# Six of eight images ahead of the edge gathers, two beside them, and a histogram over every 32nd edge

### What does this kernel compute?

```python
x = relu(sum over 32 paths of relu(bn3(conv1x1(relu(bn2(conv3x3(relu(bn1(x @ w1))))))))  + x)
t = _to_tokens(x)                                    # 8*56*56 = 25088 tokens of 64
t = t + _L1_attn_ref(_ln_t(t), ...)                  # 8 heads of 8, 7x7 window inside each image (3136 tokens)
t = t + _L1_ffn_ref(_ln_t(t), ...)

# _L1_ffn_ref: a graph attention over edges gives the gates of 4 experts, the best 2 are mixed
h = (x_flat @ W_gat).reshape(M, HEADS, NUM_EXPERTS)
src = jnp.concatenate([edge_index[0], loops]); dst = jnp.concatenate([edge_index[1], loops])
e = leaky_relu((h * att_src).sum(-1)[src] + (h * att_dst).sum(-1)[dst], 0.2)
ee = jnp.exp(e - segment_max(e, dst)[dst])
alpha = ee / (segment_sum(ee, dst)[dst] + 1e-16)
agg = segment_sum(h[src] * alpha[:, :, None], dst) + b_gat
scores = layernorm(agg).reshape(M, HEADS, NUM_EXPERTS).mean(1)
topk_s, topk_i = top_k(scores, 2); w = softmax(topk_s)
out = sum over e of g_e * (gelu(x @ W1[e] + b1[e]) @ W2[e] + b2[e])
```

### What was edited?

The program is now two stages and the finish. The first stage holds the convolution of images 0 to 5, attention strips 0 to 73, and the table of the first 16384 tokens, the only ones that edges name. In the second stage GpSimd gathers the rows of four chunks, issues the 128 scatters and gathers the other twelve chunks, while the other engines do the convolution of images 6 and 7, strips 74 to 111, three scans, the table of the last 8704 tokens, and then the FFN beside the scans. The histogram takes only the last edge of each group of 32 (64 columns in place of 2048); 128 indirect gathers of 32 keys each, issued during the first attention part, then settle each node's place inside its group. The second product of the FFN gives channels by tokens, with its bias added on ScalarE, and the finish turns it back on TensorE. The value windows of attention are written out once into a DRAM buffer by ten DMAs an image, so that a strip loads them with one DMA, and attention no longer issues DMAs from GpSimd.

```diff
--- before.py
+++ after.py
+GROUP = 32
+GROUPS_ALL = EDGES // GROUP
+HOT = 16
 AHEAD = 4
+EARLY = 6
+EARLY_STRIPS = 74
+ZEROS = 2048
+SCANS_FIRST = 3
+EXPS_AFTER = tuple(4 * (c - 3) for c in range(15)) + (49,)
...
-SORT_SLOTS = (5, 6, 7, 8, 9, 10, 11, 12, 13)
+SORT_SLOTS = (4, 5, 6, 7, 8, 9, 10, 11, 12, 13, 14)
-SORT_FIRST = 44
+SORT_FIRST = 20
...
+            def widen(n):
+                last = n * TILES + TILES - 1
+                for g in range(last - 2, last + 1):
+                    sp.wait_ge(qkv_stored[g % 3], 64 * (g // 3 + 1))
+                rows = vpad_dram[image0 + n]
+                for kx in range(WIN):
+                    sp.dma_start(vwin_dram[image0 + n, :, kx],
+                                 bass.AP(rows.tensor, rows.offset + kx * C, [[PW * C, PH], [QCOLS * C, BLOCKS], [1, C]])).then_inc(widened, 16)
...
+    def digits(self, dve):
+        done = self.link = Link(dve, self.done_sem)
+        lasts = self.dst[:].rearrange("p (g k) -> p g k", k=GROUP)[:, :, GROUP - 1]
+        dve.wait_ge(self.key_in, 64)
+        dve.tensor_copy(self.psI, self.iota[:]).then_inc(self.iota_set, 1)
+        done(dve.tensor_scalar(self.dst[:], self.key[:], SRC_BITS, NODES - 1, ALU.logical_shift_right, ALU.bitwise_and))
+        done(dve.tensor_scalar(self.group[:], lasts, 127, None, ALU.bitwise_and))
+        done(dve.tensor_copy(self.digit[:, 0, :], self.group[:]))
+        done(dve.tensor_scalar(self.group[:], lasts, 7, None, ALU.logical_shift_right))
+        done(dve.tensor_copy(self.digit[:, 1, :], self.group[:]))
+        dve.wait_ge(self.iota_set, 1)
+        for g in range(self.COLS // HOT):
+            for d in range(2):
+                m = dve.tensor_tensor(self.hot[d][:, g * HOT:(g + 1) * HOT, :], self.psI.unsqueeze(1).to_broadcast([128, HOT, 128]),
+                                      self.digit[:, d, g * HOT:(g + 1) * HOT].unsqueeze(2).to_broadcast([128, HOT, 128]), ALU.is_equal)
+        m.then_inc(self.hot_ready, 1)
+    def count(self, pe):
+        pe.wait_ge(self.hot_ready, 1)
+        for c in range(self.COLS):
+            m = pe.matmul(self.psC, self.hot[1][:, c, :], self.hot[0][:, c, :], start=c == 0, stop=c == self.COLS - 1)
+        m.then_inc(self.counted, 1)
+        pe.wait_ge(self.totals, 1)
+        pe.matmul(self.psB, self.before[:], self.base[:], start=True, stop=True).then_inc(self.based, 1)
+        pe.wait_ge(self.grouped, 1)
...
+    def gather_keys(self, pool):
+        rows = self.key_dram.rearrange("p (g k) -> (p g) k", k=GROUP).bitcast(I32)
+        pool.wait_ge(self.grouped, 1)
+        for t in range(128):
+            pool.indirect_dma_start(out=self.keys[:, t, :], out_offset=None, in_=rows,
+                                    in_offset=bass.IndirectOffsetOnAxis(ap=self.group_ix[:, t:t + 1], axis=0)).then_inc(self.keys_in, 16)
+        pool.wait_ge(self.keys_in, 16 * 128)
...
+    def gathers(self, pool, table_dram, adst_dram, b_dram):
+        keep = self.keep
+        pool.indirect_dma_start(out=keep.b_first[:], out_offset=None, in_=adst_dram,
+                                in_offset=bass.IndirectOffsetOnAxis(ap=keep.first_ix[:, 0:1], axis=0)).then_inc(self.b_gathered, 16)
+        for c in range(NFC):
+            if c == AHEAD:
+                for t in range(128):
+                    pool.indirect_dma_start(out=b_dram, out_offset=bass.IndirectOffsetOnAxis(ap=keep.posi[:, 1, t:t + 1], axis=0),
+                                            in_=keep.node_dst[:, t, :], in_offset=None,
+                                            bounds_check=EDGES - 1, oob_is_err=False).then_inc(self.b_placed, 16)
+            s = c % AHEAD
+            pool.wait_ge(self.edge_in[s], (c // AHEAD + 1) * 16)
+            for f in range(FC):
+                pool.indirect_dma_start(out=self.row[s][:, f, :], out_offset=None, in_=table_dram[0:NODES],
+                                        in_offset=bass.IndirectOffsetOnAxis(ap=keep.edge[s][:, 0, f:f + 1].bitcast(I32), axis=0)
+                                        ).then_inc(self.rows_in[s], 16)
+    def open(self, sp, b_dram):
+        sp.wait_ge(self.b_gathered, 16)
+        sp.wait_ge(self.b_placed, 16 * 128)
+        sp.dma_start(b_dram.rearrange("(p x) h -> p x h", p=128)[:, 0, :], self.keep.b_first[:]).then_inc(self.b_started, 16)
+        sp.wait_ge(self.b_started, 16)
+        b_view = b_dram.rearrange("(p k f) h -> k p f h", p=128, f=FC)
+        for par in range(2):
+            sp.dma_start(self.bsrc[par][:], b_view[par]).then_inc(self.b_in[par], 16)
+    def out(self, sp, c, b_dram, edge_dram, state_dram):
+        b_view = b_dram.rearrange("(p k f) h -> k p f h", p=128, f=FC)
+        state_view = state_dram.rearrange("(p k f) c -> k p f c", p=128, f=FC)
+        sp.wait_ge(self.scanned, c + 1)
+        sp.dma_start(state_view[c], self.state[c % 2][:]).then_inc(self.state_out[c % 2], 16)
+        if c + AHEAD < NFC:
+            sp.dma_start(self.keep.edge[c % AHEAD][:], edge_dram[c + AHEAD]).then_inc(self.edge_in[c % AHEAD], 16)
+        if c + 2 < NFC:
+            sp.dma_start(self.bsrc[c % 2][:], b_view[c + 2]).then_inc(self.b_in[c % 2], 16)
...
+            for t in range(TILES_Z):
+                gelus(t)
+                if t > 0:
+                    outputs(t - 1)
+                for c in range(SCANS_FIRST, NFC):
+                    if EXPS_AFTER[c] == t:
+                        edge.exps(act, c)
+            outputs(TILES_Z - 1)
+            for c in range(SCANS_FIRST, NFC):
+                if EXPS_AFTER[c] >= TILES_Z:
+                    edge.exps(act, c)
+            for par in range(2):
...
-    conv_phase(nc, io, t1, q, kpad, vpad, ordered)
-    attention_phase(nc, io, t1, q, kpad, vpad, t2)
-    with ExitStack() as ctx:
-        index = Index(nc, ctx, ctx, ordered, digit, edge, first, ends)
-        table_phase(nc, io, range(N), t2, z, table, adst, index=index)
-    edge_phase(nc, io, z, table, adst, digit, edge, node, first, b, state, y)
-    finish_phase(nc, io, state, node, first, ends, table, adst, y, t2, out)
+    y = dram("y", [EXPERTS * C, TOKENS])
+    with ExitStack() as lasting:
+        soft = lambda name: lasting.enter_context(nc.semaphore(name))
+        with ExitStack() as whole:
+            conv_weights, keep = ConvWeights(nc, whole), Keep(nc, whole)
+            edge_in = [soft(f"e_edge_in{i}") for i in range(AHEAD)]
+            with ExitStack() as ctx:
+                stage = Semaphores(nc, ctx)
+                with nc.Block() as block:
+                    conv_part(nc, block, stage, conv_weights, io, 0, EARLY, True, t1, q, kpad, vpad, vwin, ordered, b)
+                clear(nc, stage.all)
+            with ExitStack() as ctx:
+                stage = Semaphores(nc, ctx)
+                index = Index(nc, ctx, stage, soft, keep, io, ordered, edge_rows, node, first, ends)
+                with nc.Block() as block:
+                    attention_part(nc, block, stage, io, 0, EARLY_STRIPS, t1, q, kpad, vwin, t2, index=index)
+                with nc.Block() as block:
+                    table_part(nc, block, stage, conv_weights, keep, io, 0, NODES // 128, True, t2, z, table, adst, index=index, edge_in=edge_in)
+                clear(nc, stage.all)
+            with ExitStack() as ctx:
+                stage = Semaphores(nc, ctx)
+                edge = Edge(nc, ctx, stage, soft, keep)
+                edge.edge_in = edge_in
+                conv_over, attention_over, table_over = stage("conv_over"), stage("attention_over"), stage("table_over")
+                with nc.Block() as block:
+                    @block.gpsimd
+                    def _(pool):
+                        edge.gathers(pool, table, adst, b)
+                    conv_part(nc, block, stage, conv_weights, io, EARLY, IMAGES - EARLY, False, t1, q, kpad, vpad, vwin, ordered, b, over=conv_over)
+                    attention_part(nc, block, stage, io, EARLY_STRIPS, IMAGES * STRIPS, t1, q, kpad, vwin, t2, begin=conv_over, over=attention_over)
+                    edge.tiles(nc, ctx)
+                    @block.sync
+                    def _(sp):
+                        sp.wait_ge(attention_over, 1)
+                        edge.open(sp, b)
+                        for c in range(SCANS_FIRST):
+                            edge.out(sp, c, b, edge_rows, state)
+                    @block.vector
+                    def _(dve):
+                        dve.wait_ge(attention_over, 1)
+                        edge.start(dve)
+                        for c in range(SCANS_FIRST):
+                            edge.scans(dve, c)
+                    @block.scalar
+                    def _(act):
+                        act.wait_ge(attention_over, 1)
+                        for c in range(SCANS_FIRST):
+                            edge.exps(act, c)
+                    @block.tensor
+                    def _(pe):
+                        pe.wait_ge(attention_over, 1)
```

(278 more changed lines are left out.)

1910 lines of the change are left out of this document (845 added, 1065 removed).

### What did one profiled run look like?

One profiled execution on the slowest core, in us unless ns is written; L12 is line 12 of the kernel. 1 busy time (PEld: TensorE's weight loads), 2 busy tenths in 40 slices (PEclk: granted clock), 3 DMA queues, 4 the chain that ended last, 5 costly groups with the idle time before them and its releaser, 6 DMA issues. The chain is left out here.

```text
span 6624.5 us, 60648 instructions
## 1 busy us (share of the span) xinstructions
PE 3002.6 (45%) x16592; PEld 2109.7 (32%) x16592; DVE 3002.1 (45%) x4301; ACT 1456.9 (22%) x5679; POOL 2970.5 (45%) x3274
## 2 busy tenths in 40 slices
PE   2888888869999760000444241311313130130620
PEld 1445455458888650000233120200202120120410
DVE  5888888649999731010899120110101011010358
ACT  0334343348888510000000010000000000010110
POOL 1000000026667537777000657575675757667045
PEclk9788888769999855555555555555555555555555
DMA  6566556646666450000000011110111111011143
GB/s 141 87 95 96 94 94 95 95 75 102 101 104 103 87 146 8 8 7 8 3 3 3 10 37 25 34 28 14 45 15 34 25 34 28 14 45 15 58 166 118
DMA packets 583690, 381.06 MB, mean 58 GB/s; under 512 B 404996, under 2 KB 524852, under 8 KB 577748
## 3 DMA queue, kind: packets, MB, share of 16 engines
q1 hardware_dynamic: 384376, 216.58, 14.6%
q10 hardware_dynamic: 89403, 109.89, 9.4%
q0 software_dynamic: 109728, 52.69, 6.7%
HBM read 232.80 MB, written 145.29 MB: 57 GB/s over the span
## 5 line engine op out<-in xcount | busy, mean ns | idle before, releaser
L1569 POOL DMA_INDIRECT e_row<-scratch_table,e_edge x2048 | 2014.2, 983 | 989.2 <-issue 680.8
L1750 PE MATMUL f_psY<-f_w,f_hid 128*128 128x64 f32 x1568 | 363.0, 425 | 1657.4 <-ACT f_hid L1701 1292.2
L1633 DVE TENSOR_TENSOR f_y<-f_psY,f_b 128x1024 f32<-128x1024 f32 x49 | 59.8, 1219 | 2298.5 <-DMA scratch_t<-t 1711.2
L1750 PEld LDWEIGHTS f_psY<-f_w,f_hid 128*128 128x128 f32 x1568 | 342.5, 330 | 1753.4 <-ACT f_hid L1701 1371.8
L1608 DVE TENSOR_TENSOR i_hot<-f_psH,i_digit 128x1024 bf16<-128x1024 f32 x512 | 582.3, 1211 | 640.0 <-DMA scratch_parts<-h2p 356.8
L1701 ACT ACTIVATE f_hid<-f_psH,f_b 128x512 f32<-128x512 f32 x196 | 131.4, 687 | 2933.9 <-PE f_psH L1745 1351.7
L1733 PE MATMUL f_psH<-i_hot 128*128 128x128 bf16 x2048 | 264.8, 310 | 958.3 <-DVE i_hot L1608 761.2
L964 POOL MEMSET a_wproj<- 128x128 f32 x1 | 0.2, 210 | 1367.4 <-POOLq L161 1367.4
L1077 ACT ACTIVATE prob<-psS,low 128x100 f32<-128x100 f32 x1568 | 514.1, 373 | 61.9 <-DVE low L1110 61.9
L1733 PEld LDWEIGHTS f_psH<-i_hot 128*128 128x128 bf16 x2048 | 197.3, 140 | 1025.7 <-DVE i_hot L1608 825.7
L472 PE MATMUL psH<-h,c_w 128*128 128x448 f32 x1008 | 511.5, 595 | 3.8 <-ACT h L584 2.0
(11 more groups left out here) (281 smaller groups left out, 5329.9 us busy)
## 6 DMA issues: line engine op xcount, KB each, us to landing
stack<-scratch_parts ACTq DMA_DIRECT2D x504, 112.0 KB
e_row<-scratch_table,e_edge POOLq DMA_INDIRECT x2048
scratch_y<-f_y ACTq DMA_DIRECT2D x49, 512.0 KB
scratch_state<-e_state SPq DMA_DIRECT2D x16, 1536.0 KB, 6.0
g_y<-scratch_y SPq DMA_DIRECT2D x24, 1024.0 KB
val<-scratch_vpad SPq DMA_DIRECT2D x672, 35.0 KB
scratch_parts<-h2p ACTq DMA_DIRECT2D x56, 336.0 KB, 3.3
keys<-scratch_kpad SPq DMA_DIRECT2D x112, 155.0 KB
```

Of the source, the lines that this page charges most:

```text
L1569: pool.indirect_dma_start(out=row[s][:, f, :], out_offset=None, in_=table_dram, in_offset=bass.IndirectOffsetOnAxis(ap=edge[s][:, 0, f:f + ...
L1750: m = pe.matmul(psY[par][:, j, e * C:(e + 1) * C], hid[e][:, j * 128:(j + 1) * 128], w2[:, e, :], start=True, stop=True)
```

### What were the times without the change?

| | before |
|---|---|
| median of 3 runs | 5607.36 us |
| runs | 5578.9, 5607.36, 5610.69 us |
| span of the profiled execution | 6624.5 us |
| PE busy | 3002.6 us (45%) |
| DVE busy | 3002.1 us (45%) |
| ACT busy | 1456.9 us (22%) |
| POOL busy | 2970.5 us (45%) |
| DMA | 381.06 MB, mean 58 GB/s |

### Faster or slower?

The edit saved 6.8% of the run time.

The changed kernel takes 5217.7 us (median of 4 runs, 5214.92 to 5221.61) against 5602.75 us (5578.9 to 5610.69): a ratio of 0.9316, with an interval of 0.9296 to 0.9335, or 385 us less. The forecast was 5170 us.

The account below looks back on a forecast made before the run. The phases were taken to run in series, with GpSimd's gathers pacing the edge phase. Savings of 620, 270, 250 and 45 us against costs of 680 and 70 us gave -435 us, so 5170 us, range 4980 to 5420.

Parts of the forecast that it names:

- the finish: Last phase, after the edge phase: about 400 us, and equal before and after the change.
- That GpSimd paces the edge stage: Edge phase: GpSimd's gathers set the pace, about 1.33 us for a gather with its issue when unprofiled.
- the crawl beside the gathers: Edge phase before: TensorE records come one per gather and the histogram ends at 3666 us; taken for an effect of profiling.
- The rival: Second stage: the crawl is real unprofiled, adding about 600 us, time near 5770 us; slower by over 1% had chance 0.06.
- The histogram against the four chunks of gathers: Edge phase: 620 us of histogram leave the path, 680 us of four chunks' gathers that it hid come onto it.
- such a loss: Second stage: a milder loss, gathers slowed by the convolution's DMA traffic at a share of 0.60; no size given.
- A wait of chunk 4 for the first scan, 70 us: Second stage: chunk 4 waits for the first scan, putting about 70 us on the path.
- That two images and 38 strips fit beside the stream: Second stage: they need about 700 us and fit under 640 gathers and scatters, 850 us.
- Two images' convolution off the path, 270 us: First stage: two images' convolution leaves the path, 330 us less the sort packed into 42 tiles, about 270 us.
- Attention and table, 295 us: First stage: 38 strips at 8.2 less index work save 250 us, a third of the table 45 us.
- the new index work: Attention: 60 us of added work, set against the 312 us that 38 strips save.
- The sum: Whole kernel: -620 - 270 - 250 - 45 + 680 + 70 = -435 us, giving 5170 us.

### Why was the prediction right, and which of its terms were not?

**The main cause.** The kernel's end is set by when GpSimd can begin its 2048 gathers and 128 scatters, since from then on they run almost without a pause. The change lets them begin after six images, 74 strips and the rows of 16384 tokens: at 2013.1 us in place of 2459.2 us, which is 446 us earlier. The stream itself got 51 us longer (2899.3 us from its first to its last gather, against 2848.1 us), and what follows the last gather stayed (301 and 305 us). That is -446 + 51 - 4 = -399 us, the difference of the two spans 5213.7 and 5612.4 us; the medians differ by 385 us. The prediction put the finish at about 400 us and took it as equal; it is shorter than that, as the 305 us hold all of it, and near equal. With one wait added that holds the gathers back until the second attention part is over, and nothing else changed, the kernel took 5960.67 us in place of 5217.7 us. So the overlap is worth 743 us. Without it the new layout would be 350 us slower than the kernel before (5610.81 us beside that run).

**That GpSimd paces the edge stage: right.** The prediction put a gather with its issue at 1.33 us. In an undisturbed profile of the kernel before, the 2848.1 us of its stream, less 166 us of scatters, make 1.310 us each. With 768 gathers left out of the last twelve chunks the changed kernel took 4229.27 us, 1.287 us less for each. The Trainium skill, GPSIMD Engine Reference, Key points, says that GpSimd is the only option for indirect DMAs; this kernel issues every one of them there, and no run here tried another engine. The profile shows a gather as 944 ns in the median, and over the first 512 the next begins 1.27 to 1.35 us after it on average. The Trainium skill, Perfetto Trace Analysis, Per-instruction lifecycle: what the profiler-reported window actually captures, advises timing GpSimd by the spacing of starts. The run with gathers left out agrees: its 1.287 us lie near the spacing and well above 944 ns.

**That the crawl beside the gathers would not be there without the profiler: right, for a wrong reason.** The profile that the prediction read had about one TensorE record to a gather (272 against 294), a histogram that ended at 3672 us, and 308.5 us of waits for edge loads. The prediction took this for an effect of profiling. It was one disturbed execution: profiled again, the same kernel spans 5612.4 us, its 512 compares run back to back from 2463.9 to 3042.0 us, and the waits for edge loads are 32.8 us. None of the 19 recorded times of that kernel, 5578.9 to 5619.03 us, shows the crawl, and what disturbed the one execution stays open. The clue was in the page: a profiled span 1017 us above the median. The rival, that the crawl is real and would make the changed kernel slower at 5770 us, fell with it.

**The histogram against the four chunks of gathers: a step that failed.** The prediction took 620 us of histogram off the path and put 680 us of gathers on it, a loss of 60 us. But in the kernel before both began together, so only the longer of the two was ever on the path, and that was the gathers: they gave way to the scatters at 3112 us, and the places that the histogram yields were ready 64 us earlier, at 3048 us. The kernel before with 7/8 of its histogram left out took 5612.16 us against 5610.81 us, ratio 0.9998. In this place the change gained and lost nothing, but for what the work beside the stream costs it: the first 512 gathers take 1.349 us each beside convolution and attention and 1.271 us when held back until these are over, 40 us in all, and the scatters 11 us more. The prediction named such a loss, but put no term for it.

**A wait of chunk 4 for the first scan, 70 us: no new cost.** The stream waits 31.3 us for edge loads after the change, and waited 32.8 us before it.

**That two images and 38 strips fit beside the stream: right, with less room.** The prediction had 700 us of them under 850 us of gathers and scatters. They took 792 us (2013 to 2805 us), and the last scatter started 868 us after the first gather.

**Two images' convolution off the path, 270 us: missed by a part of the change that the sum left out.** The first stage's convolution ends at 1279 us against 1400 us, which is 121 us less. The ten copies an image that write out the value windows go through SyncE's queue, where ten issues take 81 us, and the next loads of x stand behind them (73.4 us of TensorE waits). Behind the last tile the compute engines then stand idle for 82 us, where 32 us are left without the copies. With these copies replaced by fills of the same bytes in long packets the kernel took 5095.53 us, 122 us less, and the convolution ended at 1153 us, 247 us under that of before: near the 270 us of the sum. A copy moves 217 KB in packets of 256 bytes (64 channels of 4 bytes). The Trainium skill, DMA: Bandwidth & Descriptors, Specifications, puts the least transfer for full rate at 512 B. Five fills of the same bytes hold the queue for 10 us, which points the same way, but they also leave out the reads, so no run here shows that the packet size alone is the cause. The sort, packed into 42 tiles in place of 56, stayed as it was in that run, so it is not what the 122 us were.

**Attention and table, 295 us: 30 us short.** From the end of the convolution to the first gather before took 1059 us and takes 734 us now, 325 us less. Of these 275 us are attention (867 us before, 592 us now, up to the last projection of a strip) and 50 us the table (192 and 142 us), where the prediction had 250 and 45 us. A strip took 7.29 us before and takes 7.31 us now, from the first projection to the last, so 38 strips are 277 us and not 312 us. The 60 us set against them for the new index work did not show: at 275 us saved it costs next to nothing, unless the single value load of a strip hides some of it, which no run here separates.

**The sum.** The prediction had -435 us, made of -270, -295, +60 and +70. The spans show -121, -325, +51 and -4. The convolution term was 149 us too good and the others together 113 us too bad, so the sum was 36 us too good by the spans, and the 5170 us lay 48 us under the measured median. That the forecast came so near is in part luck: errors of 149 and 113 us cancelled.

### What carries over to other kernels?

Find the engine whose list of issues sets the end, and ask first when that list can begin; everything that its first entry doesn't need can go beside it. Two pieces of work that start together cost the longer one, so a saving in the shorter is worth nothing, and it must not stand in the sum. A long copy issued from a queue that also carries loads for the running stage must be priced as time of that queue. And when the profiled span is far above the times of the kernel's other runs, profile again before reading any wait in it.

### What did the runs show of the hardware?

A profiled execution can be disturbed throughout one phase: beside GpSimd's gathers TensorE's matmuls and weight loads then advanced by about one per gather (272 records to 294 gathers in 400 us), with VectorE 41 us busy in those 400 us, against 400 us in the same window of a second profile of the same kernel. What caused it stays open; none of the 19 recorded times of that kernel shows it.

Gathers lose little to the work beside them: in a stage whose convolution window has a DMA share of 0.60, the spacing of the first 512 was 1.349 us against 1.271 us alone, 6% more; whether DMA traffic or the engines cost that is not shown. Nor did they slow attention: from the first clearing of a tile to the last projection the 38 strips of the second stage took 318.1 us beside the gathers (2483.0 to 2801.1) and 317.9 us with the gathers held back (2488.7 to 2806.6). The two images before them took 386.0 us against 380.8 us, from their first product to VectorE's last sum with the tokens (2014.9 to 2400.8 and 2027.3 to 2408.1).

The issue of a DMA is not always short: a copy of the value windows, 62 padded rows by 14 blocks, so 868 pieces of 256 bytes from DRAM to DRAM, held SyncE's queue for 6.2 us in the median and 15 us at most, where a load of x takes 0.5 us.
